# Four graph layers in one kernel: a new written order of the work on all four engines

## What was changed

The same steps, with the same instructions, stand in another order on PE, ACT, POOL and DVE in the first stretch, in the loop body and in the last stretch. Since the new order lets POOL raise its counters before DVE has raised its share, each of the two counters with mixed writers becomes two: `first_xT_ready` and `first_xb_ready` are raised by DVE for group 0, `xT_ready` and `xb_ready` by POOL alone, with counts smaller by one group.

```diff
-        xb_ready = sem("xb_ready")
+        first_xb_ready, xb_ready = sem("first_xb_ready"), sem("xb_ready")
...
             def s1(g, kn, first=False):
-                pe.wait_ge(xT_ready, count(g, kn))
+                if first and kn == 0:
+                    pe.wait_ge(first_xT_ready, g + 1)
+                else:
+                    pe.wait_ge(xT_ready, count(g, kn - 1))
...
-            def y0(g, kn):
-                pool.wait_ge(xb_ready, count(g, kn))
+            def y0(g, kn, first=False):
+                if first:
+                    pool.wait_ge(first_xb_ready, g + 1)
+                else:
+                    pool.wait_ge(xb_ready, count(g, kn - 1))
                 pool.wait_ge(z0_ready, count(g, kn))
```

In the first stretch the lists of PE and ACT change as follows (POOL's and DVE's change in the same way; `xT_lo_part(0, 1)` and `(1, 1)` move from ahead of `power(0, 0, 0)` to places behind `norm0(2, 0)`, and `weights_lo` keeps its place on DVE ahead of `x1_lo(0)`):

```diff
             def first_iteration():
-                for g in (0, 1):
-                    s2(g, 0)
+                s2(0, 0)
                 attention_vectors()
-                for g in (2, 3):
-                    s2(g, 0)
-                for g in (0, 1):
-                    s1(g, 1, first=True)
...
+                s4(3, 0)
+                s1(0, 1, first=True)
+                s1(1, 1, first=True)
+                s5(0, 0, first=True)
...
                 z0(0, 0)
+                z0(1, 0)
+                z0(2, 0)
+                weights_hi()
...
                 xT_hi_part(0, 1)
-                z0(1, 0)
-                weights_hi()
-                xT_hi_part(1, 1)
-                z0(2, 0)
```

In the loop body's list for PE, `s8a(3)` moves behind two other products and `s10(3)` ahead of `s11(0)`:

```diff
                 s8b(2, k)
+                s3(1, k + 1)
+                s3(2, k + 1)
                 s8a(3, k)
-                for g in (1, 2):
-                    s3(g, k + 1)
+                s8b(3, k)
                 s9(3, k)
...
                 s10(2, k)
+                s10(3, k)
                 s11(0, k)
-                s10(3, k)
```

More of the change, by code:

```diff
@@ L448, in last_iteration @@
             def last_iteration(k):
-                for g in range(SLOTS):
-                    s6(g, k)
+                s6(0, k)
+                s6(1, k)
+                s6(2, k)
+                s6(3, k)
                 s7(0, k)
@@ L652, in iteration @@
+                x1_hi(2, k + 1)
+                exp(0, k)
+                if ahead:
+                    xT_hi_part(2, k + 2)
+                exp(1, k)
+                p12(2, k)
+                alpha_hi_part(0, k)
                 if ahead:
                     xT_hi_part(3, k + 2)
-                for g in (0, 1):
-                    exp(g, k)
-                logits(2, k)
-                x1_hi(2, k + 1)
-                x1_sum(1, k + 1)
-                alpha_hi_part(0, k)
-                exp(2, k)
@@ L875, in iteration @@
-                power(0, 1, k + 1)
+                power(0, 2, k + 1)
                 norm0(1, k + 1)
-                power(0, 2, k + 1)
+                if ahead:
+                    xT_lo_part(1, k + 2)
+                diag_sum(1, k + 1)
                 norm0(2, k + 1)
+                power(0, 3, k + 1)
+                diag_sum(2, k + 1)
                 alpha(0, k)
-                power(0, 3, k + 1)
+                alpha(1, k)
                 norm0(3, k + 1)
-                for g in (1, 2):
-                    alpha(g, k)
+                alpha(2, k)
@@ L884, in iteration @@
                 power(1, 0, k + 1)
-                for g in (1, 2):
-                    diag_sum(g, k + 1)
                 masked(0, k + 1)
                 mean_scale(1, 0, k + 1)
+                if ahead:
+                    xT_lo_part(2, k + 2)
+                    xT_lo_part(3, k + 2)
+                alpha(3, k)
                 diag_sum(3, k + 1)
+                power(1, 1, k + 1)
+                q_lo(0, k)
+                q_lo(1, k)
+                diag_lo(0, k + 1)
+                masked(1, k + 1)
@@ L890, in iteration @@
+                mean_scale(1, 1, k + 1)
+                q_lo(2, k)
                 if ahead:
-                    for g in (1, 2):
-                        xT_lo_part(g, k + 2)
                     x_bias(0, k + 2)
-                alpha(3, k)
-                q_lo(0, k)
-                for g in (1, 2):
-                    power(1, g, k + 1)
-                for g in (1, 2):
-                    masked(g, k + 1)
-                mean_scale(1, 1, k + 1)
-                q_lo(1, k)
-                for g in (0, 1, 2):
-                    diag_lo(g, k + 1)
@@ L904, in iteration @@
-                for g in (2, 3):
-                    q_lo(g, k)
+                diag_lo(1, k + 1)
+                diag_lo(2, k + 1)
+                q_lo(3, k)
+                power(1, 2, k + 1)
+                masked(2, k + 1)
                 mean_scale(1, 2, k + 1)
-                diag_lo(3, k + 1)
+                power(3, 0, k)
                 power(1, 3, k + 1)
@@ L910, in iteration @@
                 mean_scale(1, 3, k + 1)
-                power(3, 0, k)
+                if ahead:
+                    x_bias(1, k + 2)
+                diag_lo(3, k + 1)
                 mean_scale(3, 0, k)
@@ L914, in iteration @@
                 mean_scale(3, 1, k)
-                if ahead:
-                    x_bias(1, k + 2)
-                    xT_lo_part(3, k + 2)
                 power(3, 2, k)
@@ L934, in last_iteration @@
                 mean_scale(2, 3, k)
-                for g in range(SLOTS):
-                    alpha(g, k)
-                for g in range(SLOTS):
-                    q_lo(g, k)
-                for g in (0, 1):
-                    power(3, g, k)
-                for g in (0, 1):
-                    mean_scale(3, g, k)
+                alpha(0, k)
+                alpha(1, k)
+                alpha(2, k)
+                alpha(3, k)
+                q_lo(0, k)
+                q_lo(1, k)
+                q_lo(2, k)
+                q_lo(3, k)
+                power(3, 0, k)
+                mean_scale(3, 0, k)
+                power(3, 1, k)
+                mean_scale(3, 1, k)
                 power(3, 2, k)
@@ L1128, in first_iteration @@
                 mask_of_x1(3, 0)
-                variance_eps(1, 2, 0)
+                xd_lo(1, 0)
                 statistics(1, 3, 0)
                 variance_eps(1, 3, 0)
-                for g in range(SLOTS):
-                    xd_lo(g, 0)
-                for g in range(SLOTS):
-                    from_ring(g, t2_hi_ready, 0, t2_ready)
+                xd_lo(2, 0)
+                xd_lo(3, 0)
+                from_ring(0, t2_hi_ready, 0, t2_ready)
+                from_ring(1, t2_hi_ready, 0, t2_ready)
```

499 lines of the change are left out of this document (265 added, 234 removed).

## The computation

```python
x = layernorm(x + L0(x, adj))   # h = x W0 + b0 ; (adj h) / rowsum(adj)
x = layernorm(x + L1(x, adj))   # relu((adj x) W1) * mask(x != 0)
x = layernorm(x + L2(x, adj))   # relu(D (adj + I) D x W2 + b2), D = rowsum(adj + I) ** -0.5
x = layernorm(x + L3(x, adj))   # T = adj * exp(leaky(s_j + s_i)), rows scaled to sum 1
                                # relu(x Wk0 + T (x Wk1 + T (x Wk2)) + biases)
```

## Where the time went without the edit

| | |
|---|---|
| median of 3 runs | 599.43 us (599.04 to 599.85) |
| profiled execution, its own time | 597.33 us |
| its span, first to last instruction | 595.5 us |
| busy: PE, DVE, POOL, ACT | 543.3, 536.2, 471.0, 425.3 us |
| first stretch, to the first s6 | 0 to 61.1 us |
| each pass of the loop body | 69.0 to 69.9 us |
| the seventh pass | 476.8 to 541.8 us |
| last stretch | 541.8 to 595.5 us |

### Profiler output for the unedited kernel

How to read it: one execution, slowest core, us unless ns; L and a number is a source line. 1 busy time by engine, 2 the same in 40 slices (tenths; PEclk the granted TensorE clock), 3 DMA queues, 4 the chain that set the end, 5 groups by cost and what they waited for, 6 DMA issues and landing times.

```text
span 595.5 us, 12249 instructions
## 1 busy us (share of the span) xinstructions
PE 543.3 (91%) x4044; PEld 512.1 (86%) x4044; DVE 536.2 (90%) x1213; ACT 425.3 (71%) x937; POOL 471.0 (79%) x575
## 2 busy tenths in 40 slices
PE   5687999999999999999999999998999999987983
PEld 5577998999899998999889998898889998887873
DVE  3779899999999999998999999998999989999666
ACT  5467788488866878578884878667785778756653
POOL 3799699888997799878997889887998788773243
PEclk9979999999999999999999999999999999999998
DMA  8613101431132300322014311324003210101001
GB/s 285 236 56 113 47 19 22 157 101 58 35 106 70 141 18 18 113 98 106 18 36 141 122 35 35 106 70 141 18 18 111 100 37 1 54 19 71 1 1 70
DMA packets 25222, 44.73 MB, mean 75 GB/s; under 512 B 3184, under 2 KB 3824, under 8 KB 25200
## 3 DMA queue, kind: packets, MB, share of 16 engines
q1 hardware_dynamic: 24336, 43.79, 22.1%
q10 hardware_dynamic: 864, 0.66, 0.3%
HBM read 36.05 MB, written 8.39 MB: 75 GB/s over the span
## 4 chain that ended last, share of the span: by engine, by line
PE 36%; DVE 29%; POOL 14%; issue 8%; ACT 8%; DMA 2%; SPq 2%; ACTq 0%; POOLq 0%; DVEq 0%
PE pair L260 8%; PE pair L262 8%; PE pair L261 8%; DVE nod_lo L1013 6%; POOL rstd L767 4%; PE ring L260 4%; ACT X L566 3%; DVE P L1047 3%; PE ring L262 3%; PE ring L261 3%; POOL tmp L789 3%; DVE ring L1055 3%; DVE stats L975 3%; DVE powin L980 2%; DMA xT_in<-xT_dram 2%
## 5 line engine op out<-in xcount | busy, mean ns | idle before, releaser
L767 POOL TENSOR_TENSOR rstd<-powin,minus_half 128x2 f32<-128x2 f32 (+1 forms) x128 | 107.9, 843 | 58.9 <-DVE nmean L981 58.9
L566 ACT ACTIVATE X<-X,nmr,rstd 128x256 f32<-128x256 f32 x192 | 103.5, 592 | 30.4 <-POOL nmr L776 30.1
L975 DVE BATCH_NORM_STATS2 stats<-X 128x6 f32<-128x512 f32 x128 | 89.5, 704 | 1.6 <-POOL X L760 1.2
L260 PE MATMUL ring<-adj_hi,nod_lo 128*128 128x256 f32 x256 | 74.9, 292 | 13.3 <-DVE X L1060 8.1
L260 PE MATMUL ring<-W_hi,fea_lo 128*128 128x256 f32 x256 | 72.5, 283 | 0.9 <-DVE fea_lo L967 0.8
L261 PE MATMUL ring<-adj_lo,nod_hi 128*128 128x256 f32 x256 | 73.0, 285 | 0.0
L262 PE MATMUL ring<-adj_hi,nod_hi 128*128 128x256 f32 x256 | 72.8, 284 | 0.0
L262 PE MATMUL ring<-W_hi,fea_hi 128*128 128x256 f32 x256 | 71.7, 280 | 0.0
L261 PE MATMUL ring<-W_lo,fea_hi 128*128 128x256 f32 x256 | 71.4, 279 | 0.0
L487 ACT ACTIVATE fea_hi<-ring 128x512 fp32r<-128x512 f32 x96 | 55.3, 591 | 22.2 <-PE ring L322 12.2
L967 DVE TENSOR_TENSOR fea_lo<-ring,fea_hi 128x512 fp32r<-128x512 f32 x96 | 63.8, 681 | 2.9 <-ACT fea_hi L487 2.6
(11 more groups left out here) (109 smaller groups left out, 2125.8 us busy)
## 6 DMA issues: line engine op xcount, KB each, us to landing
adj_in<-adjT_dram SPq DMA_DIRECT2D x64, 256.0 KB, 3.2
xT_in<-xT_dram SPq DMA_DIRECT2D x32, 256.0 KB, 3.5
X<-x_dram SPq DMA_DIRECT2D x32, 256.0 KB, 2.6
out_dram<-X SPq DMA_DIRECT2D x32, 256.0 KB, 2.0
P<-wk_dram SPq DMA_DIRECT2D x3, 256.0 KB, 8.4
P<-w_dram SPq DMA_DIRECT2D x2, 256.0 KB, 8.0
X<-bk_dram SPq DMA_DIRECT2D x3, 128.0 KB, 7.8
P<-w_dram ACTq DMA_DIRECT2D x1, 256.0 KB, 3.9
```

Source lines behind the costliest of these rows:

```text
L260: mm(o, lhs(1, t, i), rhs(0, t), start=t == 0, stop=False)
L566: last = nc.scalar.activation(nodes(X[min(l + 1, 3)][g])[:, t, :], nodes(X[l][g])[:, t, :], ACT.Identity, scale=rstd[l][g][:, t:t + 1], bi ...
L767: tt(rstd[l][g][:, 0:n], powin[l][g][:, 0:n], minus_half[:, 0:n], ALU.pow).then_inc(rstd_ready[l], 1)
L975: nc.vector.bn_stats(stats[l][g][:, :], by_turns(X[l][g])).then_inc(st_ready[l], 1)
```

## Measured

Run time went down by 3.9%.

The changed kernel takes 576.00 us (median of 4 runs, 573.31 to 576.88); the kernel before took 599.23 us beside it (4 runs). The ratio is 0.9606, 95% interval 0.9571 to 0.9641. The profiled execution took 576.36 us, with a span of 574.6. I had forecast 590.3 us and a range from 581: the direction was right, the size was not.

The account below looks back on a forecast made before the run. PE (66.59 us) and DVE (65.60) both nearly fill the 69.10 us pass, with POOL holding DVE. Terms −7.0 − 1.6 − 0.5 = −9.1 from 597.33, plus 2.1, give 590.3 us; forecast case 584 to 597, range 581 to 602.

Parts of the forecast that it names:

- Waits that go: Loop body: PE's waits for `q_lo(0)` 0.3, `q(1)` 0.3, `x3T(3)` 0.5 and `y3(3)` 1.3 us per pass should vanish.
- They are all that another order can take from it on PE's side: Loop body: PE's four listed waits, 2.4 us a pass, with 66.59 us busy fill the pass of 69.10 us.
- New waits, 1.4 us a pass: Loop body: waits that come at `s8b(1)` 0.4, `s3(2)` 0.6 and `s5(3)` 0.4 us; bounds 0 and 3.3.
- the wait I had forecast at `s5(3)`: Loop body, PE: `s5(3)` may still wait for `y3(3)`, from nothing to 1.3 us, taken as 0.4.
- First rival, the holds only move: Loop: POOL's 7.5 us of holds on DVE stay, PE waits elsewhere; about 597.3 us, chance 0.17.
- third rival: Loop: all four PE waits go and none comes; 579 us, chance 0.13.
- Second rival, DVE stands still behind `p0(3)` and `p2_lo(3)`: Loop: DVE idles for late `s8a(3)` and `s8b(3)`, +8.4 us; about 607.8 us, chance 0.20.
- First stretch, −1.6: Before the loop: earlier `norm0` and `s3(0)` against two `s1` products moved there; −1.6 us, between −4.0 and +1.0.
- The seventh pass as one of seven, −1.0: Seventh pass: counted with the same net gain of 1.0 us as the other passes, −7.0 us for seven.
- Last stretch, −0.5: After the passes: `s10(3)` ahead of `s11(0)` halves the 1.0 us wait for `q_lo(3)`; bounds −1.0 and +0.7.

Follow-up runs that it names:

- e7: Kernel before, with POOL's `x_bias(1)` and `xT_lo_part(3)` moved early in the loop: 599.43 us, ratio 1.0033 to the kernel before.
- e13: Changed kernel with POOL's `x_bias(1)` alone put late in the loop: 577.11 us, ratio 0.9637 to the kernel before.
- e8: Changed kernel with POOL's `x_bias(1)` and `xT_lo_part(3)` put back late in the loop: 604.50 us, ratio 1.0123 to the kernel before.
- e16: Changed kernel with two neighbouring DVE steps exchanged in the loop, `alpha_lo_part(3)` behind `y1(2)`: 586.05 us, ratio 0.9793 to the kernel before.
- e15: Changed kernel with POOL's `x_bias(1)` and `xT_lo_part(3)` late and cut to 64 columns, and `masked(1)` moved ahead of `q_lo(0)`: 580.48 us.
- e2: Kernel before with the new loop body on DVE and POOL alone: 633.91 us, ratio 1.0561 to the kernel before.

## Afterwards

### Why the prediction was wrong, point by point

- *Waits that go: `q_lo(0)`, `q(1)`, `x3T(3)`, `y3(3)`.* Right, all four. For `y3(3)` the reason was only half right: in the new order it needs POOL's two steps out of the way, but e7 and e13 show that the hold of `xd_lo(3)` is not by itself what the pass costs (1.92 us in e13, and no wait of PE).
- *"They are all that another order can take from it on PE's side" (2.4 us a pass).* This step failed. The pass gave 3.8 (3.6 against the pass whose rows were shown). PE's busy time itself fell, 66.59 to 65.50 us with the same products, because 66.59 held waiting. After, with no wait near (PE's timeline):

```profile
222.13 0.28 PE L260 MATMUL ring<-adj_hi,nod_lo 128*128 128x256 f32 x1
222.25 0.28 PE L261 MATMUL ring<-adj_lo,nod_hi 128*128 128x256 f32 x1
222.37 0.28 PE L262 MATMUL ring<-adj_hi,nod_hi 128*128 128x256 f32 x1
```

  A matmul starts every 0.12 us and is recorded for 0.28, so the first 0.16 us of each hole (0.28 less 0.12) are covered by the record of the last matmul before it, and a delay shorter than that lists no idle time at all. 2.4 us listed plus 1.1 of busy time are 3.5 of the 3.6. The Trainium skill, "Perfetto Trace Analysis", in "Identifying the Most-Contended Engine", says that the busy share of matmuls is not a good measure of how near a kernel is to its limit. This trace agrees, with a busy time that lost 1.1 us without losing work.
- *New waits, 1.4 us a pass.* This step failed as well: none came. In the changed kernel `p2_lo(0)` ends 19.98 us into the pass and `s8b(1)` starts at 20.27; `y3(3)` ends at 61.91 and `s5(3)` starts at 62.63. For `s3(2)` I had let POOL hold the steps in front of `x1_lo(2)`. DVE's timeline there, `leaky(1)`, a mask, a variance, the copy of `x3T(3)`, `x1_lo(2)`:

```profile
219.81 0.68 DVE L1071 SCALAR_TENSOR_TENSOR tmp<-tmp 128x512 f32<-128x512 f32 x1
220.42 0.15 DVE L1036 TENSOR_SCALAR mask<-absum 128x2 f32<-128x2 f32 x1
220.49 0.16 DVE L1017 TENSOR_SCALAR powin<-stats 128x2 f32<-128x2 f32 x1
...
220.63 0.68 DVE L1004 TENSOR_TENSOR fea_lo<-ring,fea_hi 128x512 fp32r<-128x512 f32 x1
221.23 0.81 DVE L1045 TENSOR_TENSOR nod_lo<-X,nod_hi 128x512 fp32r<-128x512 f32 x1
```

  All run nearly free, and `x1_lo(2)` ends at 222.04, before `s3(2)` starts at 222.49. I had carried DVE's old pace into the new order. e8 shows the other side: with holds back, the wait I had forecast at `s5(3)` is there with 1.8 us.
- *First rival, the holds only move.* Wrong for this order (7.5 to 1.0 us), and right as a mechanism: in e7 they moved (7.1 us left, with `xd_lo` at 5.7 instead of 7.1 and the variances at 6.4 instead of 5.4), and in e8 and e16 they came back (4.6 and 2.5). That the third rival, in which the waits go and none comes, had a chance of only 0.13 was the error of judgement. Which instruction starts first can't be read from the lists, and the two outcomes lay 0.2 us of POOL's time apart: that this list came out on the good side was, for what the forecast knew, luck. The rival's 579 also took 3.0 us for the first stretch, a figure that the section on it does not have; with its −1.6 the sum is 580.5.
- *Second rival, DVE stands still behind `p0(3)` and `p2_lo(3)`.* Measured: 0.13 and 0.36 us a pass, too little to decide. By its own working the two waits were up to 1.5 and 0.8 us, not 1.3 and 1.1; their sum is the same.
- *First stretch, −1.6.* `s3(0)` started at 32.01, where I had put it, but by another path, so by luck. The first `norm0` ended at 29.72 and not near 27: its two halves took 3.27 us beside `weights_lo` on DVE, and 1.52 before. `weights_lo` ended at 29.44, about 1.5 us earlier and not 0.8, and DVE then stood still for 0.67 us until ACT had made `x1_hi(0)` of that `norm0`. Of the 1.8 us won at `s3(0)` only 0.6 was left at `s6(0)`: from the one to the other it took 28.4 us instead of 27.3. The two `s1` products now stand there, as the upper bound had it, and the mean granted clock was 0.89 instead of 0.93; no run parts the two. In runs with this first stretch the first `s6(0)` starts between 59.6 and 61.5 us, with the old one between 60.9 and 61.6, so 0.6 is no more than the spread. `norm0`, `x1_lo(0)` and `s3(0)`:

```profile
26.45 3.27 POOL L811 TENSOR_SCALAR X<-X,nmean,rstd 128x256 f32<-128x256 f32 x2 [0.19 <-POOL rstd L796]
```

```profile
31.21 0.75 DVE L1045 TENSOR_TENSOR nod_lo<-X,nod_hi 128x512 fp32r<-128x512 f32 x1 [0.67 <-ACT nod_hi L500]
```

```profile
32.01 0.58 PE L260 MATMUL ring<-adj_hi,nod_lo 128*128 128x256 f32 x1 [9.25 <-DVE nod_lo L1045]
```

- *The seventh pass as one of seven, −1.0.* Wrong by sign: +1.9, of which 1.3 went with the low clock. I had counted it like a looped pass, though it lacks the POOL step that sets the meeting and the `s1` products.
- *Last stretch, −0.5.* +0.5, at a mean granted clock of 0.90 instead of 0.96. Over the runs the stretch took 52.6 to 54.3 us with the new list and 53.6 to 56.5 with the old one. At clocks of 0.95 to 0.96 it was 52.6 and 52.9 us with the new list (e15, e13) and 53.6 with the old one (e2 and before), so the list was worth about what I had said or a little more, and the kernel before was profiled in one of its shortest last stretches.

Summed by these: the six passes were forecast at −6.0 and came at −22.7. Of the difference, some 8 us (6 × 1.4) are the new waits that did not come and some 7 (6 × 1.2) the undercounted holes; the rest is mostly that the six passes before had a mean of 69.3 us and not the 69.1 of the one I read.
